# Four mixture-of-experts stages: their loops in pairs of blocks, and 1/sqrt of the norms by Newton steps on VectorE

## The edit

The loop on TensorE takes two blocks a turn. The part of the norms inside it becomes a function that is called for both blocks at the end of a turn. Behind stages 1, 3 and 5, VectorE computes 1/sqrt from the bits of the number and three Newton steps, in two halves at two places of its own loop; ScalarE's root and VectorE's reciprocal are dropped there (they stay in stage 0's norm, and in those behind the mixers). Intermediate values lie in the buffer of the squares.

```diff
         def steps(st, name):
-            if name in ("centred", "squared", "var", "std", "rstd", "rstd_back", "chan"):
+            if name == "std":
+                return 0 if st - 1 in FFN else 8
+            if name in ("centred", "squared", "var", "rstd", "rstd_back", "chan"):
                 return 8
...
+        def ln_power(v, link, st, n, half):
+
+            y, x, t = rstd[:, n % 2, :], squares[:, n % 2, 0:P], squares[:, n % 2, P:2 * P]
+
+            def newton():
+                link(v.tensor_tensor(t, y, y, ALU.mult))
+                link(v.scalar_tensor_tensor(t, t, -0.5, x, ALU.mult, ALU.mult))
+                return v.scalar_tensor_tensor(y, t, 1.5, y, ALU.add, ALU.mult)
+            if half == 0:
+                v.wait_ge(S("var"), at(st, "var") + n + 1)
+                link(v.tensor_scalar(x, ln_bank(st, n)[:, 0:P], float(1e-6 if st in MIXERS else 1e-5), None, ALU.add))
+                link(v.tensor_scalar(t.bitcast(I32), x.bitcast(I32), 1, None, ALU.logical_shift_right))
+                link(v.tensor_scalar(y.bitcast(I32), t.bitcast(I32), -1.0, float(0x5f3759df), ALU.mult, ALU.add))
+                link(newton())
+            else:
+                link(newton())
+                newton().then_inc(S("rstd"), 1)
+
...
-            for i in range(SPREAD_LAG, LN3[7] + 4 if st == 3 else BLOCKS + LAG + 5):
-                if i < BLOCKS:
-                    up(i)
-                if gates_at(st, i) is not None:
-                    gates_in(gates_at(st, i))
-                if (i - SPREAD_LAG) % KS == 0 and i - SPREAD_LAG < BLOCKS:
-                    spread((i - SPREAD_LAG) // KS)
-                j = i - LAG
-                if 0 <= j < BLOCKS:
-                    down(j)
+            def norms(i):
                 if st == 3:
...
+            for i in range(SPREAD_LAG, LN3[7] + 4 if st == 3 else BLOCKS + LAG + 5, 2):
+                for u in (i, i + 1):
+                    if u < BLOCKS:
+                        up(u)
+                if gates_at(st, i) is not None:
+                    gates_in(gates_at(st, i))
+                if i - SPREAD_LAG < BLOCKS:
+                    spread((i - SPREAD_LAG) // KS)
+                for j in (i - LAG, i + 1 - LAG):
+                    if 0 <= j < BLOCKS:
+                        down(j)
+                if gates_at(st, i + 1) is not None:
+                    gates_in(gates_at(st, i + 1))
+                if KS == 1 and i + 1 - SPREAD_LAG < BLOCKS:
+                    spread(i + 1 - SPREAD_LAG)
+                norms(i)
+                norms(i + 1)
...
-                        if i == LN3[n] + 1:
-                            ln_root(a, 4, n)
...
-                    if behind(i, 3) is not None:
-                        ln_root(a, st + 1, behind(i, 3))
...
                         if s == LN3[n] - 5:
-                            ln_recip(v, 4, n)
+                            ln_power(v, link, 4, n, 0)
+                        if s == LN3[n] - 4:
+                            ln_power(v, link, 4, n, 1)
                         if s == LN3[n] - 3:
                             ln_scale(v, 4, n)
                 elif st != 7:
-                    if behind(6) is not None:
-                        ln_recip(v, st + 1, behind(6))
+                    if behind(5) is not None:
+                        ln_power(v, link, st + 1, behind(5), 0)
+                    if behind(5 + KS) is not None:
+                        ln_power(v, link, st + 1, behind(5 + KS), 1)
```

## The computation

```python
def _layernorm(x, axis=-1, eps=1e-05):
    m = jnp.mean(x, axis=axis, keepdims=True)
    v = jnp.var(x, axis=axis, keepdims=True)
    return (x - m) / jnp.sqrt(v + eps)
...
            for e in range(E):
                h = jax.nn.gelu(tokens @ w1[e] + b1[e], approximate=False)
                y = h @ w2[e] + b2[e]
                out = out + combine[:, e:e + 1] * y
```

## Baseline

| what | before |
|---|---|
| median of three runs | 2396.28 us |
| the profiled execution: its time, its span | 2398.48 us, 2396.8 us |
| TensorE (PE) busy | 1762.5 us, 74% |
| VectorE (DVE) busy | 1657.7 us, 69% |
| ScalarE (ACT) busy | 743.1 us, 31% |
| GpSimd (POOL) busy | 601.7 us, 25% |
| chain that ended last, by engine | PE 46%, DVE 38%, POOL 6%, issue 5%, ACT 1% |
| chain, its line of GpSimd's gathers (L2314) | 5% of the span, from 529 us on |
| chain, `up` (L552) and `down` (L589) | 8% each |
| mean granted TensorE clock | 0.841 of full |

### Profiler output for the unedited kernel

How to read it: one execution, slowest core, us unless ns; L and a number is a source line. 1 busy time by engine, 2 the same in 40 slices (tenths; PEclk the granted TensorE clock), 3 DMA queues, 4 the chain that set the end, 5 groups by cost and what they waited for, 6 DMA issues and landing times.

```text
span 2396.8 us, 25026 instructions
## 1 busy us (share of the span) xinstructions
PE 1762.5 (74%) x9065; PEld 793.6 (33%) x9114; DVE 1657.7 (69%) x2631; ACT 743.1 (31%) x1261; POOL 601.7 (25%) x633
## 2 busy tenths in 40 slices
PE   2654632148987567999995269799679999888889
PEld 0433321142234333444442112434332222234432
DVE  7999999985655547776775565593565555576566
ACT  2300300006611111333332245330356666500053
POOL 1000000017732775777774730000000000000000
PEclk8656765558988789999998569899789999989989
DMA  9400000000000720111111000100000000000000
GB/s 397 173 1 1 1 0 0 0 25 14 14 16 18 20 76 5 28 22 28 29 22 32 9 6 1 28 0 1 1 4 1 1 1 1 7 1 0 0 5 31
DMA packets 55212, 60.98 MB, mean 25 GB/s; under 512 B 39172, under 2 KB 49076, under 8 KB 52660
## 3 DMA queue, kind: packets, MB, share of 16 engines
q1 hardware_dynamic: 36692, 52.16, 7.4%
q0 software_dynamic: 18400, 7.24, 2.6%
HBM read 19.24 MB, written 40.11 MB: 25 GB/s over the span
## 4 chain that ended last, share of the span: by engine, by line
PE 46%; DVE 38%; POOL 6%; issue 5%; ACT 1%; POOLq 0%; DMA 0%; DVEq 0%; ACTq 0%
DVE keys L2432 15%; PE bank L1629 8%; PE bank L927 8%; PE bank L552 8%; PE bank L589 8%; POOL keys L2314 5%; DVE wide L1683 3%; PE bank L489 2%; DVE x_pair L1486 2%; PE bank L457 2%; PE bank L574 2%; POOL wide L2181 1%; PE bank L1626 1%; DVE weights_even L1675 1%; PE bank L1614 1%
## 5 line engine op out<-in xcount | busy, mean ns | idle before, releaser
L838 DVE TENSOR_TENSOR hid<-hid,bank 128x512 f32<-128x512 f32 (+1 forms) x320 | 273.0, 895 | 222.7 <-PE bank L574 221.1
L2432 DVE TENSOR_TENSOR keys<-keys 128x1024 f32<-128x1024 f32 (+1 forms) x388 | 353.4, 952 | 7.3
L1629 PE MATMUL bank<-weights_even,wide 128*128 128x512 bf16 x1401 | 355.8, 388 | 3.0 <-issue 0.4
L2159 POOL DMA_INDIRECT rows<-scratch_row,src_i x306 | 315.4, 1031 | 114.0 <-issue 91.2
L688 ACT ACTIVATE hid<-bank,weights_odd 128x512 f32<-128x512 f32 x448 | 281.2, 685 | 180.2 <-PE bank L552 178.5
L552 PE MATMUL bank<-wide,weights_odd 64*128 64x512 f32 x896 | 274.6, 696 | 18.2 <-ACT hid L688 18.2
L1683 DVE TENSOR_REDUCE wide<-bank 128x32 f32<-128x1024 f32 x119 | 145.4, 1223 | 149.9 <-PE bank L1629 148.9
L589 PE MATMUL bank<-hid,weights_odd 128*64 128x512 f32 x896 | 247.9, 634 | 0.5 <-DVE hid L838 0.5
L1629 PEld LDWEIGHTS bank<-weights_even,wide 128*128 128x128 bf16 x1428 | 142.5, 100 | 162.8 <-issue 14.5
L1638 ACT CAST wide<-bank 128x384 bf16<-128x384 f32 x238 | 102.0, 480 | 279.5 <-PE bank L1614 279.5
L2328 PE MATMUL bank<-ident,keys 128*128 128x128 f32 x224 | 55.1, 427 | 171.7 <-DVEq L2400 171.7
(11 more groups left out here) (448 smaller groups left out, 2422.3 us busy)
## 6 DMA issues: line engine op xcount, KB each, us to landing
scratch_sums<-wide SPq DMA_DIRECT2D x12, 2048.0 KB, 36.0
scratch_sums<-sums SPq DMA_DIRECT2D x17, 384.0 KB, 2.7
rows<-scratch_row,src_i POOLq DMA_INDIRECT x306, 2.4
scratch_start<-wide SPq DMA_DIRECT2D x2, 2048.0 KB, 9.5
a_dst_e<-scratch_start SPq DMA_DIRECT2D x1, 4096.0 KB, 13.7
keys<-scratch_sorted,weights_odd POOLq DMA_INDIRECT x136, 2.3
x_pair<-in_x SPq DMA_DIRECT2D x1, 2048.0 KB, 7.6
edge_i<-in_L_ffn_edge_index SPq DMA_DIRECT2D x1, 2048.0 KB, 12.4
```

Source lines behind the costliest of these rows:

```text
L838: v.tensor_tensor(blocks, blocks, bank[4 + b][:, :].unsqueeze(1).broadcast_to([P, KS, 512]), ALU.mult).then_inc(S("scaled"), 1)
L1629: m = nc.tensor.matmul(out_bank[:, :], near_hot_t[:, k % 4, b * P:(b + 1) * P], near_tab[:, i, b, :], start=False, stop=(b == 1 and i == 2))
L2159: g.indirect_dma_start(out=far_rows[:, n % 3 * FAR + c, :], out_offset=None, in_=row_d[:, :], in_offset=at(src_i[:, col:col + 1])).then_in ...
L2432: m = v.tensor_tensor(o, p, q, op)
```

## Forecast, written ahead of the run

TensorE was taken to bound the third, longest feed-forward stage. Minus 22, minus 11, plus 19 and plus 15 us gave about 1 us more; as some waits may be hidden, it said 7 us less, 2389 us, range 2362 to 2416.

## Measured

Change in run time: +2.1%.

The changed kernel takes 2449.85 us (median of four runs, 2446.16 to 2452.04) against 2396.99 us for the kernel before in the same comparison: 1.0214 times as long, 95% interval 1.019 to 1.0238. It is slower by about 53 us, outside the predicted range.

The account below looks back on a forecast made before the run.

Parts of the forecast that it names:

- The forecast's own way to slower: Norm waits 4 us (stages 3, 5), stage 1's delay outlasts gathers by 10 us: 2437 us; over 1% slower 0.18.
- The gain of the pairs: Third feed-forward stage, TensorE: neighbouring products of one kind save 0.35 us a pair, 22 us over 64 pairs.
- TensorE's wait for the root in stage 5: Scaling and six operations need 4.3 us, TensorE wants the result after 1.9: waits of 2.4 us, eight times, 19 us.
- The first feed-forward stage gains nothing: Stage 1: no gain from the change, because the chain lies on GpSimd's gathers while it runs.
- The second stage's 9 us: Stage 3: 12 us from delayed scalings, 3 from centring and variance in one pair, less 5.6 gained by pairs.
- ScalarE isn't on the chain there: At the norms: taking two table loads of 1.28 us off ScalarE each time saves nothing on the chain.
- The last stage's 5.6 us: Last feed-forward stage (stage 7): 16 pairs at 0.35 us each gain 5.6 us.

## Looking back

### Why the prediction was wrong

**The main cause.** The kernel became slower by 53 us because the Newton steps' second half, six dependent operations of 0.29 us on VectorE, was put ahead of what TensorE wants next. With these six operations left out and all else as in the change, the kernel took 2396.91 us, 0.998 of the time before the change; with them it takes 2449.85, 1.021 of it. They cost 11.7 us in stage 1, 18.8 in stage 3 and 27.7 in stage 5 (the feed-forward stages are 1, 3, 5 and 7).

The forecast was a sum of about +1 us, lowered to -7 for waits that might hide behind others. Against the sum, stage 1 brought about 24 us that it had at nothing, stage 3 some 12 more than its 9, stage 5 some 8 more than its -3, stage 7 2 more, and the stretches between the stages 6. The forecast's own way to slower, 2437 us, had a delay of stage 1 that outlasts GpSimd's gathers by 10 us and waits of 4 us a norm in stages 3 and 5: the first is the path that was taken, at more than twice the size, while the waits in stage 5 stayed at 2.46 us for seven of its eight norms.

**The gain of the pairs, 22 us in the third feed-forward stage (stage 5): right.** With one Newton step in both kernels, that stage took 289.0 us in pairs and 311.1 one block at a time. There a turn of two blocks went from 4.46 to 4.11 us on TensorE's chain, about 0.2 us of it at the first products and 0.15 at the second. The Trainium skill's page "TensorEngine Tiling (Array Packing)", section "Key Properties", says that a change of the tiling mode drains TensorE; the first products use 64-row weights and the second 64-column weights, and a pair changes between them half as often. The trace agrees with that, at 0.35 us less for two changes saved, though no run changed the tiling alone. In stages 1 and 3, where a turn has two spreads, the same pair of kernels shows next to nothing of it: 2.4 us less and 5.0 us more.

**TensorE's wait for the root in stage 5, 2.4 us a norm and 19 us in all: the wait was right, its price too small.** Seven of the eight waits are 2.46 us and the last 3.9, 21.1 us in all. Moving the same twelve operations one turn earlier took 22.8 us off the stage. But behind five of the seven waits of 2.46 us TensorE ran for some microseconds at the lower of its two clock levels: the pair of first products there took 3.31 us, and 1.99 where the clock stayed at full. With the six operations left out, TensorE's waits for the Newton steps fell by 19.2 us and its busy time, for the same products, by another 8.5. So the stage came out 5.4 us longer, not 3 shorter. The second of these terms was missing from the sum.

**"The first feed-forward stage gains nothing", because GpSimd's gathers are on the chain: the step that failed most.** The stage became 24.3 us longer, and the delay went through: the first scaling of stage 3 began 27.7 us later. The forecast had nothing for it in the likeliest case. Of the 24.3 us, 11.7 went when the second half of the steps was left out, and 8.8 more when the remaining six operations stood one scaling later, where the reciprocal had stood; the order of the products in pairs cost the stage nothing (117.6 us with it, 120.0 without). That the chain runs over the gathers says which work ended last, not by how much. VectorE, which takes both the norms of stage 1 and the comparison that needs the gathers, had waited for them only this long in the kernel before (timeline, columns as above; L2491 is that comparison):

```profile
694.33 4.43 DVE L2491 TENSOR_TENSOR keys<-keys,weights_odd 128x4096 f32<-128x4096 f32 x1 [0.68 <-DMA keys<-scratch_sorted,weights_odd]
```

The slack was 0.68 us. In the changed kernel, the last gather is issued at 692.78 us (692.00 before), and the same comparison starts at 717.20 us, with no wait for it:

```profile
717.20 4.42 DVE L2520 TENSOR_TENSOR keys<-keys,weights_odd 128x4096 f32<-128x4096 f32 x1
```

**The second stage's 9 us (stage 3: 15 of waits less 5.6 of gain): right sign, too small.** It became 21.2 us longer. The mechanism holds: with six operations fewer the stage gave back 18.8 us. The size was wrong on both sides. The gain of the pairs isn't there (with one step, 144.3 us in pairs and 139.3 without), and the clock falls behind the waits here too: 0.77 of full in this stage with the change, 0.82 in the kernel before, 0.85 without the second half.

**"ScalarE isn't on the chain there": true before the change and no longer true of the loop in pairs.** With the pairs alone, ScalarE's root kept as before, the kernel took 2415.09 us, 1.0059 times the time before, and the pairs' 22 us in stage 5 were gone: the root and two table loads of 1.28 us stand ahead of the Gelu whose bank the next turn needs, and TensorE waited 2.01 us for it. The Trainium skill, "ScalarE: Activation LUTs", section "What ACT_TABLE_LOAD costs", gives about 1283 ns for the load itself; the rows here show 1283. The clock fell behind four of the seven waits of this kind. So taking the root off ScalarE was needed for the pairs to pay, and twelve operations on VectorE cost more than it saved. The parts of the change can't be priced one by one: pairs +12.8 us, Newton steps +61.1, both together +52.9.

**The last stage's 5.6 us.** It came out 3.2 us shorter. How much of that the pairs gave isn't shown: one and the same loop of single blocks took 87.6, 86.1 and 82.5 us there in three kernels, and the clock came back to full at different times after the stage's start. In the changed kernel TensorE also waited for scalings there, seven times and 3.8 us in all, waits that the loops of single blocks don't show.

**Open.** From the last norm of stage 1 to the first product of stage 3 the three kernels with all twelve operations of the Newton steps took 663.9 to 665.2 us and the others 659.2 to 661.3. The traces show the place: in the graph attention of that stretch VectorE stands with no operation for 23.30 or 23.31 us in those three and for 19.26 us in each of the others. Some of it is made up before the first scaling of stage 3, and nothing was run on its cause. Nor was it tried whether a full-precision chain split into more and smaller parts would fit between the scalings.

### What to carry to other kernels

That one engine's work makes up the chain of waits in a stage doesn't mean that the other engines have time there: look for the length of the wait at the point where the two meet, because a wait of 0.7 us hides 0.7 us. Where two engines go in lockstep over a small ring of buffers, the price of an inserted operation is set by what stands behind it in its own queue, so place it behind what the other engine needs next, and early enough for its own user. Reordering one engine's loop moves the moments at which it asks; check each single insertion of the other engines against the new moments.

### What the runs showed of the hardware that was not expected

A wait of 2.0 to 2.5 us of TensorE in a stage where it was busy otherwise was in most cases, not in all, followed by matmuls at the lower clock level: 3.31 us in place of 1.99 for eight 512-column matmuls after a wait of 2.46 us, 3.38 in place of 1.94 for the second products behind a wait of 2.01 us. For the first of these the granted clock was 1.00 in the stretch of the wait and 0.61 in the 4 us after it. In stage 5 the clock fell behind four of seven waits of 2.01 us (pairs with ScalarE's root), behind five of seven of 2.46 us (the changed kernel), and behind all seven of 3.3 us (single blocks with the Newton steps). What decides between waits of the same length, with the same work around them, is not shown. In stage 5 of the changed kernel the loss was about 1.4 times the waits (27.7 us for 19.2 us of waiting).
